# DLRM tower: one-hots compared on VectorE from int32 ids with a column of row numbers

## What was changed

The row numbers become a column for each of the eight chunks, 8p + c, converted to fp32 once. VectorE compares the raw int32 ids with the chunk's column instead of comparing shifted fp32 ids with the constant c. ScalarE's conversions and their semaphores go, and so do the ("ids", h) entries of the three lists.

```diff
-        pidf = pids.bitcast(F32)
-        row_int = sb("row_int", [P, 1], I32)
-        row0 = sb("row0", [P, 1])
+        row_int = sb("row_int", [P, CHUNKS], I32)
+        table_row = sb("table_row", [P, CHUNKS])
...
-            nc.gpsimd.iota(row_int[:], pattern=[[0, 1]], base=0, channel_multiplier=-CHUNKS).then_inc(s_rows, 1)
+            nc.gpsimd.iota(row_int[:], pattern=[[1, CHUNKS]], base=0, channel_multiplier=CHUNKS).then_inc(s_rows, 1)
...
-            def convert_ids(i, h):
-
-                act.wait_ge(s_pids[h], i * 16 + 16)
-                part = slice(h * HALF, (h + 1) * HALF)
-                nc.scalar.activation(pidf[:, part, :], pids[:, part, :], ACT.Identity,
-                                     bias=row0[:, 0:1]).then_inc(s_pidf[h], 1)
...
-                    elif kind == "ids":
-                        convert_ids(i if what == [1] else i + 1, *what)
...
-            copy(row0[:], row_int[:]).then_inc(s_row0, 1)
-            act.wait_ge(s_row0, 1)
-            convert_ids(0, 0)
+            copy(table_row[:], row_int[:]).then_inc(s_table_row, 1)
...
-                    dve.wait_ge(s_pidf[k // HALF], i + 1)
+                    dve.wait_ge(s_pids[k // HALF], i * 16 + 16)
...
-                    last = nc.vector.tensor_scalar(onehot[k % OH_BUFS][0:ROWS, c, :], pidf[0:ROWS, k, :],
-                                                   float(c), None, ALU.is_equal)
+                    last = nc.vector.tensor_scalar(onehot[k % OH_BUFS][0:ROWS, c, :], pids[0:ROWS, k, :],
+                                                   table_row[0:ROWS, c:c + 1], None, ALU.is_equal)
...
+            dve.wait_ge(s_table_row, 1)
             for k in range(OH_BUFS):
                 one_hot(0, k)
```

More of the change, by code:

```diff
@@ L65 @@
     ("split", 0), ("split", 1), ("split", 2), ("split", 3), ("onehot", 2), ("pick", 0), ("split", 4), ("split", 5),
-    ("onehot", 3), ("onehot", 4), ("split", 6), ("onehot", 5), ("ids", 1), ("pick", 1), ("pick", 2), ("pick", 3),
-    ("pick", 4), ("onehot", 6), ("turn", 0, 0), ("turn", 0, 1), ("split", 7), ("turn", 0, 2), ("pick", 5), ("ids", 0),
+    ("onehot", 3), ("onehot", 4), ("split", 6), ("onehot", 5), ("pick", 1), ("pick", 2), ("pick", 3),
+    ("pick", 4), ("onehot", 6), ("turn", 0, 0), ("turn", 0, 1), ("split", 7), ("turn", 0, 2), ("pick", 5),
     ("onehot", 7), ("pick", 6), ("dense", 0), ("turn", 0, 3), ("pick", 7), ("turn", 0, 4), ("gram", 0, 0),
@@ L74 @@
 ORDER = [
-    ("onehot", 2), ("pick", 0), ("ids", 1), ("add", 1), ("pick", 1), ("turn", 0, 0), ("onehot", 3), ("pick", 2),
+    ("onehot", 2), ("pick", 0), ("add", 1), ("pick", 1), ("turn", 0, 0), ("onehot", 3), ("pick", 2),
     ("pairs", 1), ("turn", 0, 1), ("turn", 0, 2), ("layer", 0), ("dense", 0), ("turn", 0, 3), ("onehot", 4),
-    ("pick", 3), ("onehot", 5), ("turn", 0, 4), ("ids", 0), ("onehot", 6), ("layer", 1), ("onehot", 7), ("onehot", 0),
+    ("pick", 3), ("onehot", 5), ("turn", 0, 4), ("onehot", 6), ("layer", 1), ("onehot", 7), ("onehot", 0),
     ("pick", 4), ("pick", 5), ("pick", 6), ("pick", 7), ("turn", 1, 0), ("gram", 0, 0), ("gram", 0, 1),
@@ L84 @@
 LAST = [
-    ("pick", 0), ("ids", 1), ("add", 1), ("turn", 0, 0), ("pick", 1), ("pairs", 1), ("onehot", 2), ("turn", 0, 1),
+    ("pick", 0), ("add", 1), ("turn", 0, 0), ("pick", 1), ("pairs", 1), ("onehot", 2), ("turn", 0, 1),
     ("turn", 0, 2), ("layer", 0), ("onehot", 3), ("turn", 0, 3), ("turn", 0, 4), ("layer", 1), ("pick", 2), ("onehot", 4),
@@ L217, in dlrm_tower @@
         s_rows = sem("s_rows")
-        s_row0 = sem("s_row0")
+        s_table_row = sem("s_table_row")
         s_staged = [sem(f"s_staged{k}") for k in range(NP_)]
@@ L222, in dlrm_tower @@
         s_pids = [sem(f"s_pids{h}") for h in range(2)]
-        s_pidf = [sem(f"s_pidf{h}") for h in range(2)]
         s_onehot = sem("s_onehot")
```

## The computation

```python
e = jnp.stack([tbl_0[ids[:, 0]], tbl_1[ids[:, 1]], ..., tbl_25[ids[:, 25]]], axis=1)
combined = jnp.concatenate([e, r_dense_x[:, None, :]], axis=1)        # 27 features of 128
interact = jnp.einsum('bfd,bgd->bfg', combined, combined)
z = interact[:, _TRIU_I, _TRIU_J]                                     # 351 pairs
h = jnp.concatenate([z, r_dense_x], axis=1)
h = jnp.maximum(h @ W_top1 + b_top1, 0.0)
h = jnp.maximum(h @ W_top2 + b_top2, 0.0)
y = h @ W_top3
```

## Where the time went without the edit

| What | Value |
|---|---|
| Time, median of 3 runs | 417.62 us (415.92 to 418.33) |
| The profiled execution: its own time, its span | 417.06 us, 415.2 us |
| Busy in the span: PE, DVE, ACT, POOL | 351.6, 314.9, 277.5, 284.6 us |
| Busy in one stretch of 47.00 us (190 to 237 us): PE, DVE, ACT, POOL | 43.68, 39.50, 34.66, 35.67 us |
| GpSimd's waits for TensorE, whole run | 1.5 us in 5 waits |
| Gather, from issue to landing | 2.5 us |
| z<-z,grams 128x24 and 128x176 on DVE, mean of one | 180 ns and 342 ns |
| z<-grams 128x176 on DVE, mean of one | 512 ns |

### Profiler output for the unedited kernel

The page is one execution under the profiler, slowest core; times in us unless marked ns, Lnnn a source line. Parts: engine busy times, 40 slices in busy tenths (PEclk is TensorE's granted clock), DMA queues, the critical chain, the costliest instruction groups (busy, mean ns, idle before and its releaser), DMA issues. The chain is left out here.

```text
span 415.2 us, 7883 instructions
## 1 busy us (share of the span) xinstructions
PE 351.6 (85%) x2340; PEld 312.0 (75%) x2340; DVE 314.9 (76%) x1027; ACT 277.5 (67%) x593; POOL 284.6 (69%) x295
## 2 busy tenths in 40 slices
PE   0538685999999899898989899899989898998586
PEld 0537575888778887897779878888789777987575
DVE  4486577887898779986998689877998689655660
ACT  2464666566885598668866688569866887448732
POOL 7777777777777777777777777777777777770000
PEclk9988956899999999999999999999999999999789
DMA  7962282233213132233213231313222321120000
GB/s 199 272 181 91 63 240 74 55 118 103 65 53 115 51 107 64 67 99 105 63 52 114 73 98 51 114 51 104 63 77 82 89 83 52 52 63 7 2 1 2
DMA packets 19511, 35.45 MB, mean 85 GB/s; under 512 B 8789, under 2 KB 11357, under 8 KB 19492
## 3 DMA queue, kind: packets, MB, share of 16 engines
q0 software_dynamic: 9216, 18.89, 16.4%
q1 hardware_dynamic: 10276, 16.32, 13.0%
HBM read 35.18 MB, written 0.01 MB: 85 GB/s over the span
## 5 line engine op out<-in xcount | busy, mean ns | idle before, releaser
L355 POOL DMA_INDIRECT emb<-tbl,idx x288 | 282.7, 982 | 88.2 <-issue 86.7
L526 ACT ACTIVATE embT<-group_ps 128x512 fp32r<-128x512 f32 (+1 forms) x144 | 108.7, 799 | 76.3 <-PE group_ps L389 63.6
L526 ACT ACTIVATE grams<-gram_ps 32x216 f32<-32x216 f32 x336 | 114.1, 340 | 30.3 <-PE gram_ps L421 12.5
L677 DVE TENSOR_SCALAR onehot<-pids 125x256 fp32r<-125x256 f32 x512 | 118.8, 303 | 17.3 <-PE group_ps L389 11.6
L421 PE MATMUL gram_ps<-embT 128*128 128x224 f32 x512 | 90.9, 311 | 21.2 <-ACT grams L526 10.1
L389 PE MATMUL group_ps<-onehot,table_hi 125*128 125x256 f32 x512 | 79.9, 301 | 29.0 <-DVE table_lo L684 14.1
L421 PEld LDWEIGHTS gram_ps<-embT 128*128 128x128 f32 x512 | 71.9, 204 | 40.1 <-ACT grams L526 13.7
L389 PEld LDWEIGHTS group_ps<-onehot,table_hi 125*128 125x128 f32 x512 | 69.3, 200 | 33.5 <-issue 17.8
L713 DVE COPY grams<-gram_ps 32x216 f32<-32x216 f32 x176 | 67.3, 385 | 16.2 <-PE gram_ps L421 12.3
L694 DVE TENSOR_TENSOR embT<-group_ps,embT 128x512 fp32r<-128x512 f32 (+1 forms) x80 | 48.8, 633 | 37.6 <-ACT embT L526 37.1
L389 PE MATMUL group_ps<-onehot,table_lo 125*128 125x256 f32 x512 | 73.7, 288 | 0.0
(11 more groups left out here) (30 smaller groups left out, 93.2 us busy)
## 6 DMA issues: line engine op xcount, KB each, us to landing
pids<-picked_ids SPq DMA_DIRECT2D x16, 512.0 KB, 4.1
emb<-tbl,idx POOLq DMA_INDIRECT x288, 2.5
grams<-tbl SPq DMA_DIRECT2D x3, 448.0 KB
w_sb<-tbl SPq DMA_DIRECT2D x3, 448.0 KB
feat<-dense_x SPq DMA_DIRECT2D x8, 128.0 KB, 2.6
zT<-dense_x SPq DMA_DIRECT2D x8, 128.0 KB, 2.1
w_sb<-w_pairs SPq DMA_DIRECT2D x1, 512.0 KB
w_sb<-w SPq DMA_DIRECT2D x1, 512.0 KB
```

Source lines behind the costliest of these rows:

```text
L355: nc.gpsimd.indirect_dma_start(out=emb[t][:, n, :], out_offset=None, in_=tables[f], in_offset=bass.IndirectOffsetOnAxis(ap=idx[t][:, f:f + ...
L526: return nc.scalar.activation(o, x, ACT.Copy)
L677: last = nc.vector.tensor_scalar(onehot[k % OH_BUFS][0:ROWS, c, :], pidf[0:ROWS, k, :], float(c), None, ALU.is_equal)
```

## Measured

Run time went up by 4.3%.

The changed kernel takes 435.35 us, the median of 4 runs (433.09 to 436.14), against 417.66 us before. The ratio is 1.043, with a 95% interval of 1.0391 to 1.0468: slower by 4.3%. The profiled execution took 434.86 us, its span is 433.0 us (before 415.2).

A forecast was written before the change was run, and what follows sets the result against it. GpSimd's gathers (370.9 us in all) and TensorE (busy 43.7 of every 47 us) were taken to set the pace together; 417.6 less 2.6 (some 1.6 at the end, about 1 of GpSimd's waits) gave 415.0 us, range 411.5 to 427.

The forecast's parts named there:

- The comparison keeps its rate of two elements a cycle, and int32 costs nothing: VectorE's 64 comparisons a batch, 303 ns for 256 elements, were to keep about two elements a cycle with int32 input.
- the 512 ns of the two-input operation of 176 elements: Longest time of another VectorE operation, cited as the reason that the comparisons run at about two elements a cycle.
- The column costs 0 to 30 ns each, 0 to 1.9 us a batch: Fetching the column operand in VectorE's comparisons was to add perhaps 0 to 30 ns each, 0 to 1.9 us a batch.
- the strongest way to a slower kernel: Column costing 60 ns or more per comparison, 3.8 us a batch on VectorE: picks wait, 424 us; slower had chance 0.33.
- VectorE's some 7 us of idle time takes it in: VectorE's some 7 us of idle time was to absorb the column's 0 to 1.9 us a batch.
- TensorE is relieved by one or two microseconds a batch, as most of its idle time comes from ScalarE: Taking 2.25 us a batch of conversions from ScalarE was to relieve TensorE by one or two microseconds a batch.
- At the end 1.6 us are won, and about 1 of GpSimd's 1.5 us of waits: Last transposes were to start some 1.6 us sooner; about 1 us of GpSimd's waits for TensorE might go.
- the 2.6 us: Whole gain forecast for the kernel, 417.6 less 2.6 giving 415.0 us.
- GpSimd and TensorE set the pace together: GpSimd's gathers, about 46.4 us a batch, and TensorE, busy 43.7 of every 47 us, were to bound the kernel.

## Review

### Why the prediction was wrong

The main cause: reading the compared number from a column of SBUF instead of from the instruction makes each of VectorE's comparisons longer, from 303 to 378 ns on average, 75 ns, 64 times a batch, 4.8 us. TensorE then waits for the one-hots and for what stands behind them in VectorE's order. With the column alone, fp32 ids and all of ScalarE's conversions kept, the kernel took 433.96 us against the changed kernel's 435.35 and 417.24 before. With int32 ids, a constant and no conversions it took 416.81 us, the same as before. So the loss is the column's; the int32 input and the missing conversions together changed the time by less than 0.5%.

Step by step, what the prediction said, and what was found:

- **"The comparison keeps its rate of two elements a cycle, and int32 costs nothing": right.** With a constant, int32 ids took 302 ns and fp32 ids 303. Another 128 elements took 66 ns with the column and 68 with the constant. The reason given was weak, as the 512 ns of the two-input operation of 176 elements belong to one of two such operations; the other took 342. That a `tensor_scalar` from SBUF to SBUF runs at two elements a cycle at fp32, while `tensor_tensor` runs at one, is what the Trainium skill says in "VectorE: DVE Perf Modes", section "Mode 2×_2P — use both read ports for one tensor". An estimate from that rate and the 0.96 GHz in the page's section "Specifications" is 67 ns for 128 elements, and the trace agrees with 66 and 68.
- **"The column costs 0 to 30 ns each, 0 to 1.9 us a batch": the step that failed first.** It rested on no row: no instruction of VectorE in the trace before had a column operand. Measured in one trace with both kinds: 70 ns at 128 elements and 68 at 256; in the changed kernel 75 ns on average, 4.8 us a batch. The prediction had named a column of 60 ns or more as the strongest way to a slower kernel.
- **"VectorE's some 7 us of idle time takes it in": also failed.** In the steady part VectorE was idle for about 8 of 45.07 us a batch, yet 2.47 of the 4.8 us came through. Idle time on average is no slack at a given place. With 32 of the 64 comparisons a batch reading the column, the kernel took 428.34 us where these were the comparisons of tables 4 to 7, and 423.56 where they were those of tables 0 to 3, against 417.18 before and with the same busy time of VectorE. TensorE takes a one-hot of tables 4 to 7 every 1.9 to 2.2 us, and VectorE needs 2.5 us for one with columns; the one-hot of table 1 stands ahead of a Gram copy of VectorE that TensorE waits for. The way to a slower kernel was therefore priced too low as well: one net microsecond a batch and 424 us, where a batch grew by 2.47 and the kernel by 17.7.
- **"TensorE is relieved by one or two microseconds a batch, as most of its idle time comes from ScalarE": failed.** Its three largest waits for ScalarE, 6.1, 5.1 and 2.8 us from 97 to 375 us, stood at 6.1, 4.8 and 2.8 in the kernel with the conversions gone and the constants kept. The first two end with a copy of what TensorE itself has just put into PSUM: they are the copy's own time. The third ends with a Gram copy for which ScalarE itself had waited for VectorE's transpose (1.35 us in one batch). The conversions lay in time in which ScalarE waited for TensorE: without them and without the column its busy time fell from 277.5 to 263.8 us, and its idle time ahead of the picks' copies rose from 63.6 to 69.8.
- **"At the end 1.6 us are won, and about 1 of GpSimd's 1.5 us of waits": no gain.** In that same kernel GpSimd's waits for TensorE went from 1.5 to 0.6 us, nearly as forecast, but the last transposes started at 380.42 instead of 380.65 us, 0.2 us sooner, and the time was 416.81 against 417.24 us, within the noise. So the 2.6 us did not come even without the column's cost. The last gather had landed at 375.1 us and not at about 376.
- **"GpSimd and TensorE set the pace together": failed, without effect on the sum.** A batch took 45.07 us, less than the 46.4 of its gathers, and none of TensorE's waits from 97 to 375 us was for a gather. The last gather instruction ended at 373.6 us before and 375.7 after, while the span grew from 415.2 to 433.0.

### What to carry to other kernels

Before taking a constant out of an instruction, count how often it runs: a column operand, one number per partition, cost about 70 ns per VectorE instruction here, at 128 and at 256 elements alike, so it weighs little on a few long instructions and much on 512 short ones. A wait for an engine says that its result was late, not that it was overloaded: ask whether the work to be removed stands between the operand's arrival and the result that is waited for. The engine that a wait is put down to can also be the wrong one of two that end within some 30 ns, as with the Gram copies of ScalarE (ended at 264.27 us) and VectorE (264.24) ahead of a step of TensorE that started at 264.30; the same step in the kernel before tells which of them it needs. Weigh added work by where it stands in the order: 32 longer comparisons a batch cost 6.4 us in tables 0 to 3 and 11.2 in tables 4 to 7, on an engine that was idle for almost a fifth of the time. Put on every second comparison instead they cost 3.8 us, but there VectorE's busy time rose less too, by 13.7 us instead of 18.

### What the runs showed of the hardware

- A [P, 1] fp32 operand of `tensor_scalar` in place of a constant cost 70 ns at 128 elements and 68 ns at 256, and 75 ns on average where all comparisons of the kernel had it. The minimum rose from 251 to 311 ns and the median from 280 to 342. It was the same with fp32 and with int32 ids.
- The average rose by more than the median because of a group of long comparisons: after the change 78 of the 512 took 530 ns or more, before it none did. All 78 ended 1.06 us (within 15 ns) after a gather of GpSimd had started. What holds them there was not tested.
- Int32 input to a comparison with fp32 output took 302 ns, as fp32 input did (303 ns).
- The Trainium skill says in "VectorE: DVE Perf Modes", section "Scalar operands", that a [P, 1] operand is read per partition and converted on load from its own type; the column here was fp32, so no run shows what conversion of the operand itself would cost.
